# Fused two-layer transformer: one pool of four PSUM banks, softmax sums on TensorE, padded shift transposes, another order

**Profiler page.** How to read it: one execution, slowest core, us unless ns; L and a number is a source line. 1 busy time by engine, 2 the same in 40 slices (tenths; PEclk the granted TensorE clock), 3 DMA queues, 4 the chain that set the end, 5 groups by cost and what they waited for, 6 DMA issues and landing times.

```text
span 511.4 us, 8754 instructions; the slowest of 8 cores (499.4 to 511.4 us)
## 1 busy us (share of the span) xinstructions
PE 434.3 (85%) x3056; PEld 342.1 (67%) x3056; DVE 363.5 (71%) x748; ACT 269.5 (53%) x548; POOL 193.5 (38%) x175
## 2 busy tenths in 40 slices
PE   1189899888588889867999989999989999859996
PEld 1169788755465565536898778757878665549884
DVE  0669899885988677688776758685667787465555
ACT  8224453772226565525666478672546655517762
POOL 2405542342311675644216641025443554522430
PEclk9989899986676799986999989989989898978999
DMA  7774655743493160022777625595265440004651
GB/s 187 219 199 135 178 146 190 205 128 100 125 232 74 50 165 3 2 81 81 208 211 238 166 89 142 183 191 127 63 166 139 135 93 1 3 1 109 222 182 36
DMA packets 33410, 66.51 MB, mean 130 GB/s; under 512 B 3690, under 2 KB 3690, under 8 KB 33368
## 3 DMA queue, kind: packets, MB, share of 16 engines
q1 hardware_dynamic: 33368, 65.97, 46.7%
HBM read 59.35 MB, written 6.60 MB: 129 GB/s over the span
## 4 chain that ended last, share of the span: by engine, by line
PE 60%; DVE 20%; issue 5%; ACT 5%; POOL 4%; DMA 3%; SPq 1%; DVEq 0%; ACTq 0%; POOLq 0%
PE wk L64 6%; PE ps_s L761 6%; PE wk L65 6%; PE wk L66 6%; PE ps_o L780 5%; PE ps_max L731 5%; PE ps_o L798 3%; DVE sb_raw L845 3%; PE wk L663 3%; ACT sb_pt L1134 3%; DMA sb_res<-x 2%; PE ps_max L64 2%; PE ps_max L65 2%; PE ps_max L66 2%; DVE sb_w_lo_parts L850 2%
## 5 line engine op out<-in xcount | busy, mean ns | idle before, releaser
L1191 POOL TENSOR_TENSOR sb_w_lo_parts<-sb_raw,sb_w_hi_parts 128x512 fp32r<-128x512 f32 x54 | 74.1, 1382 | 96.4 <-ACT sb_w_hi_parts L1048 96.4
L1134 ACT ACTIVATE sb_pt<-ps_s 125x448 f32<-125x448 f32 (+1 forms) x128 | 63.9, 541 | 49.8 <-PE ps_s L761 44.7
L972 DVE TENSOR_REDUCE sb_mx<-ps_max 112x1 f32<-112x376 f32 x128 | 65.5, 545 | 26.0 <-PE ps_max L731 23.1
L1048 ACT ACTIVATE sb_w_hi_parts<-sb_raw 128x512 fp32r<-128x512 f32 x112 | 65.8, 623 | 26.9 <-DMA sb_raw<-main 13.5
L761 PE MATMUL ps_s<-sb_qst,sb_kstc 98*125 98x224 f32 (+1 forms) x256 | 50.9, 313 | 6.6 <-ACT sb_pt L1134 4.3
L850 DVE TENSOR_TENSOR sb_w_lo_parts<-sb_raw,sb_w_hi_parts 128x512 fp32r<-128x512 f32 x58 | 48.2, 858 | 11.5 <-ACT sb_w_hi_parts L1048 10.3
L761 PEld LDWEIGHTS ps_s<-sb_qst,sb_kstc 98*125 98x125 f32 (+1 forms) x256 | 39.3, 203 | 21.4 <-ACT sb_pt L1134 9.3
L731 PE MATMUL ps_max<-sb_kstc,sb_qst 96*112 96x376 f32 x128 | 46.1, 403 | 8.3 <-DVE sb_mx L972 5.8
L845 DVE CUSTOM_DVE_ANT_0 sb_raw<-sb_raw,sb_cond_row 128x512 f32<-128x512 f32 x48 | 37.8, 816 | 3.6 <-DMA sb_raw<-main 3.5
L994 DVE RECIPROCAL sb_xm<-ps_o 128x224 f32<-128x224 f32 x16 | 24.9, 1556 | 18.5 <-PE ps_o L798 18.5
L731 PEld LDWEIGHTS ps_max<-sb_kstc,sb_qst 96*112 96x112 f32 x128 | 22.6, 190 | 22.9 <-issue 17.4
(11 more groups left out here) (147 smaller groups left out, 1184.2 us busy)
## 6 DMA issues: line engine op xcount, KB each, us to landing
sb_raw<-main SPq DMA_DIRECT2D x160, 256.0 KB, 3.5
sb_kstc<-kflat SPq DMA_DIRECT2D x24, 375.0 KB, 7.4
kflat<-sb_srck SPq DMA_DIRECT2D x8, 750.0 KB, 5.0
sb_craw<-ctxw SPq DMA_DIRECT2D x16, 256.0 KB, 5.0
sb_ctx_raw<-ctx SPq DMA_DIRECT2D x2, 672.0 KB
sb_row_bias<-rows SPq DMA_DIRECT2D x4, 224.0 KB, 4.5
sb_res<-x SPq DMA_DIRECT2D x1, 448.0 KB, 12.1
out<-sb_res SPq DMA_DIRECT2D x2, 224.0 KB, 2.3
```

The lines of the kernel that those rows point to most:

```text
L972: dve.tensor_reduce(mx2[:, u // 4, u // 2 % 2, u % 2:u % 2 + 1], ps_max[0:TP, b, 0:HALF], AX.X, ALU.max).then_inc(s.max_free, 1)
L1048: act.activation(split_chunk(c)[0], raw[:, i % RAW, :], ACT.Copy).then_inc(s.w_hi, 1)
L1134: act.activation(probs(p, g, c)[:, j, :, :], ps_s[0:kp, nth[e] % 2, 0:2 * N].rearrange("p (a n) -> p a n", a=2), ACT.Exp, scale=SCALE).the ...
L1191: pool.tensor_tensor(lo, raw[:, i % RAW, :], f32(hi), ALU.subtract).then_inc(s.w_lo_pool, 1)
```

**Timings so far.**

| | before |
|---|---|
| median of three runs | 512.68 us |
| the profiled execution | 513.85 us, span of its slowest core 511.4 us |
| TensorE (PE) busy | 434.3 us, 85% |
| VectorE (DVE) busy | 363.5 us, 71% |
| ScalarE (ACT) busy | 269.5 us, 53% |
| GpSimd (POOL) busy | 193.5 us, 38%, of it 51.0 us in 24 additions of `e` (L1221, L1224, L1226) |
| shift transposes (L747) | 128, mean 220 ns, 11.7 us in all |
| mean granted TensorE clock by core | 0.908 (slowest core) to 0.936 (fastest core, span 499.4 us) |
| chain that ended last | PE 60%, DVE 20%, issue 5%, ACT 5%, POOL 4%, DMA 3% |

**Computes.**

```python
# per core: x (224, 512), ctx (750, 512), cond (512); 16 heads of 32; two layers, all float32
def layer(x, ctx, cond):
    n = ln(x) * (1 + scale0) + shift0             # scale/shift: products of cond
    q, k, v = split(n @ Wqkv)                     # layer 0: rope on q and k; layer 1: biases
    x = x + [gate *] softmax(q @ k.T / sqrt(32)) @ v @ Wo      # self-attention, 224 keys
    q = (ln(x) [* (1 + scale1) + shift1]) @ Wq
    k, v = [ln](ctx) @ Wk, [ln](ctx) @ Wv         # layer 1 normalizes ctx
    x = x + softmax(q @ k.T / sqrt(32)) @ v @ Wo2              # cross-attention, 750 keys
    h = gelu((ln(x) * (1 + scale2) + shift2) @ W1)             # 2048 wide
    return x + [gate *] (h @ W2)                  # [..]: layer 1 only
out = layer1(layer0(x))
```

**Modification.**

1. `wk` has four banks, used by the projections and by the maxima, the bank least recently given out first; `ps_max` is gone. In the feed-forward two of the four hold the output.
2. Values and sums have a bank each. The sums of a key tile are computed with its values, in `a`; `z` and `e` are gone. The feed-forward's first product rotates over four banks instead of three.
3. A shift transpose has 98 columns of weights, of which 96 are zero, and writes 98 rows instead of 2.
4. `ORDER` and the lists that give the subtraction of each low part to VectorE or GpSimd are new; three more kinds of low part can go to either engine. The ctx weights have two raw buffers instead of three, and another order.

```diff
-CRAW, CSLOTS = 3, 5
+CRAW, CSLOTS = 2, 5
-WORK_BANKS, MAX_BANKS = 3, 2
+WORK_BANKS, Y_BANKS = 4, (2, 3)
...
-lXXXnCCwlnXXXCwwwwTwCXXCVVwwWwxxwKKffCwHKhhVfHZKwwwwwVkkkhfHkHZfwwhfwmmVkkhwVCmmtwwkwwfmKwssCCmvwwwtKHKsLkhfHskkmhkatwWm
+CXXXXXXXllnnCwwwTwwCCXwwwWxxKKwwHCCwKHwKZwwfCVVwVfwhfhHKHkkZKkkhffwwwwVkkhmmHHhVkmmwwkfwwwwttVCCsZhCfsfKsmmwwwvtWmwskHkm
...
-PPVPPPPVPPVPPVPVPVPVPVPPPPVPVPPVPPVVVVVPVVVVPVPVPPVVPPPVPPPPVVPVVVPVVVVPPPPPPVVPVVPPVPVVVVVVVPPVVVPPPPVVVVPVVVVV
-CTX_LO_ENGINES = "PPVPVPPPPPPPPPPP"
+    w="PVPVVPVPVVVVVPPPPPVVPPPPPPPVPPPVPPVVPVVPPVVVPVPPVPPPPVVVPPPPPVVVPVVPVPPVVVVVPPPPPPPVVPPPVVVPVVVVVVPVPPVPPPPPPPVP",
+    cw="PVVVVVPVVPPPPPPV",
+    hc="VVVPVPPVPVVPPPPP",
+    x="PPVVPVPPPVVV",
+    d="VVVPVPPVPVPVPPVP",
...
-                self.banks[e] = [(used + i) % WORK_BANKS for i in range(wide)]
+                self.banks[e] = [b for b in oldest if not (in_ffn and b in Y_BANKS)][:wide]
...
-        ps_max = psum("ps_max", [P, MAX_BANKS, 512])
-        ps_o_all = psum("ps_o", [P, 512])
-        ps_o, ps_sum = ps_o_all[:, 0:N], ps_o_all[:, N:2 * N]
-        ps_u = [ps_s[:, 0, 0:N], ps_s[:, 1, 0:N], ps_o]
-        ps_y = ps_max[:, 0:TT]
+        ps_o_all = psum("ps_o", [P, 2, 512])
+        ps_o, ps_sum = ps_o_all[:, 0, 0:N], ps_o_all[:, 1, 0:N]
+        ps_u = [ps_s[:, 0, 0:N], ps_s[:, 1, 0:N], ps_o, ps_sum]
+        ps_y = wk[:, Y_BANKS[0]:Y_BANKS[0] + TT]
...
-                            mm = pe.matmul(to[STACK:STACKM, c0:c0 + TP], mhl[:, j, q, :], ident_bf[0:TP, 0:TP], start=True, stop=True)
+                            mm = pe.matmul(to[0:STACKM, c0:c0 + TP], mhl[:, j, q, :], ident_bf[0:TP, 0:TP], start=True, stop=True)
...
                     for k in range(2):
+                        kt = 2 * c + k
                         for j in range(HG):
-                            kt, h = 2 * c + k, g * HG + j
-                            mm = pe.matmul(ps_o[HD * j:HD * (j + 1), 0:N], vals[0:kp, kt, HD * h:HD * (h + 1)], probs(p, g, c)[:, j, k, :],
-                                           start=(kt == 0), stop=(kt == tiles - 1))
+                            h = g * HG + j
+                            pe.matmul(ps_o[HD * j:HD * (j + 1), 0:N], vals[0:kp, kt, HD * h:HD * (h + 1)], probs(p, g, c)[:, j, k, :],
+                                      start=(kt == 0), stop=(kt == tiles - 1))
+                        for j in range(HG):
+                            mm = pe.matmul(ps_sum[HD * j:HD * (j + 1), 0:N], ones[0:kp, 0:HD], probs(p, g, c)[:, j, k, :], start=(kt == 0), stop=(kt == tiles - 1))
                     mm.then_inc(s.av_done, 1)
```

More of the change, by code:

```diff
@@ L95, in ctx_stream @@
     return [c for layer in range(2) for c in
-            [("fc", layer, 0)] + [("vc", layer, k) for k in range(KT)] + [("fc", layer, g) for g in range(1, NG)]]
+            [("fc", layer, 0), ("fc", layer, 1)] + [("vc", layer, k) for k in range(KT)] + [("fc", layer, 2), ("fc", layer, 3)]]
 MAIN, CTX = main_stream(), ctx_stream()
@@ L120 @@
[L120 to L124, removed]
@@ new lines @@
+ssmmhsmmshmassmmmtswwmskmmaLsmmtsmksCmsmmmaossmdmmmssCCaammssmmmsskktmtmmmssmmmmssmaossmmsmmdsammssmtsAsasstassssssoassd
+BXXXssaaoXydywwwwwrrKllnnHXxxbXXXwuwwuwuwwuDwwDDwwuwuwwwuwDwwwDwKuwwKDDwuuwwDDwwHuwwwwKWuuDDDwwwwwwuuuwwDDDwDrrCwZwVllnn
+wxxVwwwffhhHwfCfkkhkkhHfwwmmwwfKtZkkkmmshkhftmsmmmwwsswwkkkktfmthhmsswwmmvwttgwwswwwaosWkkkkdssmmmwmaowssHtwwVtssadssKoa
+dyodbyrrVVllLLnnxxwwVCwffhhHZKkkkwwwmmmmmfmmmmKmtHHmmmmssmmkfmtmmmssmmmssmmsmsmahmmssmmmstskLbamtmmssmkmmssmmasostmssmhm
+asmsdZmmmsmskastLmmksswwmmmmsmaossmmmmssatssdmmmmsmsaatssgossssssassssaadyodywwwrrllnnxxbwuuuwwwDDwuwuuwDuwwDDwwuwwDwwuw
@@ L138, in events_by_kind @@
+DuDDwwwuwwuwDuDDwwuuuDwwDDDrr
+"""
+LO_ENGINES = dict(
+    w="PVPVVPVPVVVVVPPPPPVVPPPPPPPVPPPVPPVVPVVPPVVVPVPPVPPPPVVVPPPPPVVVPVVPVPPVVVVVPPPPPPPVVPPPVVVPVVVVVVPVPPVPPPPPPPVP",
[3 more added lines that the diff above has]
+    d="VVVPVPPVPVPVPPVP",
+)
 def events_by_kind():
@@ L156, in events_by_kind, with lo_signal @@
         s=[e + (j,) for e in ctx_tiles for j in range(HG)], a=ctx_tiles,
-        e=[e for e in ctx_tiles if e[0] in cross and e[2] < CT // 2 - 1], z=groups, o=groups, d=groups,
+        o=groups, d=groups,
         y=[(p, part) for p in attention for part in range(2)], r=tiles, u=slices, dn=slices)
     return {kind: [(kind,) + e for e in es] for kind, es in rest.items()}
+LO_EVENTS = {kind: [e for e in es if kind != "w" or MAIN[e[1]][0] not in ("mod", "gate")] for kind, es in events_by_kind().items() if kind in LO_ENGINES}
+LO_ON_POOL = {e: letter == "P" for kind, es in LO_EVENTS.items() for e, letter in zip(es, LO_ENGINES[kind], strict=True)}
+LO_SIGNALS = dict(w="w_lo", cw="c_lo", x="x_lo", d="a_lo", hc="fc_lo")
+def lo_signal(e):
+    return LO_SIGNALS[e[0]] + ("_pool" if LO_ON_POOL[e] else "_dve")
 def make_schedule():
@@ L230, in __init__ @@
         self.fc_hi = new("fc_hi")
-        self.fc_lo = new("fc_lo")
+        self.fc_lo_pool = new("fc_lo_pool")
+        self.fc_lo_dve = new("fc_lo_dve")
         self.rows_done = new("rows_done")
@@ L245, in __init__ @@
         self.av_done = new("av_done")
-        self.e_added = new("e_added")
-        self.sum_full = new("sum_full")
         self.a_rec = new("a_rec")
@@ L251, in __init__ @@
         self.a_hi = new("a_hi")
-        self.a_lo = new("a_lo")
+        self.a_lo_pool = new("a_lo_pool")
+        self.a_lo_dve = new("a_lo_dve")
         self.u_full = new("u_full")
@@ L284, in counts @@
             return dict(mod_done=1)
-        return {"w_hi": 1, "w_lo_pool" if lo_on_pool(c) else "w_lo_dve": 1}
+        return {"w_hi": 1, lo_signal(e): 1}
     if kind == "cw":
-        return {"c_hi": 1, "c_lo_pool" if ctx_lo_on_pool(e[1]) else "c_lo_dve": 1}
-    if kind in ("f", "h", "fc", "hc", "rb", "y", "r", "o", "m", "x"):
+        return {"c_hi": 1, lo_signal(e): 1}
+    if kind == "hc":
+        return {"fc_hi": 1, lo_signal(e): 1}
+    if kind == "d":
+        return {"a_hi": 1, lo_signal(e): 1}
+    if kind in ("f", "h", "fc", "rb", "y", "r", "o", "m", "x"):
         p = e[1]
-        layer = p if kind in ("fc", "hc") else p // 3
+        layer = p if kind == "fc" else p // 3
     if kind == "f":
@@ L306, in counts @@
     if kind == "x":
-        return {"x_full": 1, "x_mod": 2, "x_hi": 2, ("x_lo_pool", "x_lo_dve")[e[2]]: 2}
+        return {"x_full": 1, "x_mod": 2, "x_hi": 2, lo_signal(e): 2}
     if kind == "o":
@@ L313, in counts @@
         ctx=dict(ctx_full=1, ctx_hi=1, ctx_lo=1),
-        h=dict(f_hi=1, f_lo=1), hc=dict(fc_hi=1, fc_lo=1), k=dict(k_full=1, k_out=1), v=dict(rows_done=TT * KT, v_out=TT),
+        h=dict(f_hi=1, f_lo=1), k=dict(k_full=1, k_out=1), v=dict(rows_done=TT * KT, v_out=TT),
         vc=dict(vc_full=1, vc_out=1), t=dict(shift_full=1, shift_free=1), s=dict(s_full=1, s_free=1), a=dict(av_done=1),
-        d=dict(a_hi=1, a_lo=1), u=dict(u_full=1, g_flat=1, g_hi=1, g_lo=1), dn=dict(dn_done=TT),
-        e=dict(e_added=2 if e[-1] else 1), z=dict(sum_full=1), kw={}, kf={},
+        u=dict(u_full=1, g_flat=1, g_hi=1, g_lo=1), dn=dict(dn_done=TT),
+        kw={}, kf={},
     )[kind]
@@ L327, in __init__ @@
         self.nth, seen = {}, {}
-        self.banks, self.held_by, last, used = {}, {}, {}, 0
+        self.banks, self.held_by, last = {}, {}, {}
+        oldest, in_ffn = list(range(WORK_BANKS)), False
         for e in self.events:
@@ L335, in __init__ @@
             seen[group] = self.nth[e] + 1
-            if e[0] in ("x", "ctx", "f", "fc", "k", "t", "v", "vc", "gate") or (e[0] == "y" and e[2] == 0):
+            if e[0] == "dn" and e[2] == 0:
+                in_ffn = True
+                self.banks[e] = list(Y_BANKS)
+            elif e[0] in ("x", "ctx", "f", "fc", "k", "t", "v", "vc", "gate", "m") or (e[0] == "y" and e[2] == 0):
                 wide = 2 if e[0] in ("v", "y") else 1
-                self.banks[e] = [(used + i) % WORK_BANKS for i in range(wide)]
+                self.banks[e] = [b for b in oldest if not (in_ffn and b in Y_BANKS)][:wide]
+            elif e[0] == "r" and e[1] % 3 == 2 and e[2] == TT - 1:
+                in_ffn = False
+            if e in self.banks:
                 self.held_by[e] = [last.get(b) for b in self.banks[e]]
@@ L341, in __init__ @@
                     last[b] = (e, i)
-                used += wide
+                    oldest.remove(b)
+                    oldest.append(b)
         self.before, prior = {}, {}
@@ L368, in ago, with lo_ready @@
             return b[-n] if len(b) >= n else None
+        def lo_ready(e, i=None):
+            name = lo_signal(e)
+            sem = dict(w_lo_pool=s.w_lo_pool, w_lo_dve=s.w_lo_dve, c_lo_pool=s.c_lo_pool, c_lo_dve=s.c_lo_dve, x_lo_pool=s.x_lo_pool, x_lo_dve=s.x_lo_dve,
+                       a_lo_pool=s.a_lo_pool, a_lo_dve=s.a_lo_dve, fc_lo_pool=s.fc_lo_pool, fc_lo_dve=s.fc_lo_dve)[name]
+            return sem, at(name, e, i)
         def sb(name, shape, dt=F32):
@@ L454, in chunk_ready @@
         def chunk_ready(c):
```

(95 more changed lines are left out.)

42 lines of the change are left out of this document (13 added, 29 removed).

**Forecast.** TensorE was taken to bound the attention phases. From 512.7 us, 6.3 were added for sums and 4 (banks), 5 (order) and 3 (clock) subtracted, giving 507 us, range 495 to 519 us.

**Effect.** Change in run time: -8.0%.

The changed kernel takes 472.55 us (median of four runs); the kernel before takes 512.36 us beside it. The ratio is 0.9203, with a 95% interval of 0.9158 to 0.9248, so the change is worth about 40 us. In some executions of a kernel the cores of one die run at a lower clock and the time is some per cent longer; the ratios leave these executions out, the medians do not. The profiled execution took 472.68 us, and its slowest core spans 470.9 us.

What follows compares the result with a forecast made beforehand.

Steps and rivals of the forecast that it cites:

- GpSimd's additions to be off the path: GpSimd's 24 additions: 51.0 us of work, but TensorE waited for them only 0.2 us, so removing them was counted as no gain.
- the maxima's two banks: Maxima waited 5.8 us for VectorE to free one of two banks; four shared banks and a new order save perhaps 4 us.
- 5 us for the order: At the start and between phases: waits of 13.0 us for low parts and 13.1 us for normalized rows; 5 us saved for both.
- 3 us for the clock: TensorE ran at about half clock in two 10 us stretches; fuller transposes and fewer pauses save an estimated 3 us.
- 96 added sum matmuls: Cross-attention sums take 24 matmuls a group instead of 12; 96 more over eight groups at 0.066 us add about 6.3 us.
- The padded transposes: Shift transposes stream as many columns as before, so nothing was counted for them in time.
- The way to the other side: Sums cost their full 6.3 us, phase handovers stay, shared banks tie projections to the maxima's reduction: 518 us; slower chance 0.26.

**Why the prediction was wrong.**

The main cause of the gain is a new order of the events together with two changes of structure that it relies on: four PSUM banks shared by the maxima and the projections, and row sums made by TensorE with the values instead of GpSimd's additions. The new order with the old structure takes 552.7 us, the new structure with the old order 521.9 us, and both 472.6 us, against 512.4 us before. In the changed kernel, splitting the four banks into two for projections and two for maxima costs 81 us (553.8 us), and bringing GpSimd's additions back costs 34 us (506.5 us), or about 24 us with a better place for the sums (496.4 us).

These are prices within one order, the one that came with the shared banks and the sums on TensorE. No run has an order made anew for the additions or for split banks, so how much a good order could do without either change is not shown.

- The prediction took GpSimd's additions to be off the path, since TensorE waited for them only 0.2 us, and counted nothing for their removal. This step failed, and it is one of the large ones. The 0.2 us were the wait under the old order. Under the new order the additions cost 24 to 34 us. Part is direct waiting (TensorE stood 12.7 us before the sums), part is buffers of exponentials held until the additions or the sums are done (ScalarE waited 17.1 us for that, and 14.0 us once the sums were moved back), and part is VectorE, which was busy 14.9 us longer. A subtraction of four elements took 1.92 us instead of 0.18 while an addition of 2.08 us ran on GpSimd, and TensorE waited 2.77 us for it. The Trainium skill, SBUF — State Buffer, section Summary: rules for kernel authors, says that when a VectorE instruction has two SBUF inputs and GpSimd reads SBUF, the second one to issue blocks fully until the first finishes; the trace agrees, since the subtraction ended at 409.06 us and the addition at 409.03.

- The prediction priced the maxima's two banks at their 5.8 us of waiting, and four shared ones at 4 us saved. This step failed in size, and it is another large one. The waits for maxima did fall from 5.8 to 0.4 us. But the same order, sums and number of banks with no sharing take 81 us more, and with three banks for projections, two for maxima and the additions on GpSimd the order takes 552.7 us, against 506.5 us with those additions and the shared banks. With two banks for the maxima TensorE can be at most two ahead of VectorE, and reductions of maxima in a row take 0.55 to 0.56 us each; with the shared banks it can be further ahead, and they take 0.47 us. The Trainium skill, Perfetto Trace Analysis, section Matmuls, says that independent groups should rotate through different banks so that the reading of one overlaps the matmuls of the next. The groups rotate in all these kernels, so the runs do not test that rule; what they show is the price of the rotation's width under this order, 472.6 us with four banks common to both users and 553.8 us with two for each.

- The prediction counted 5 us for the order, at the start and between phases. Too small. The wait for the context's low parts fell from 13.0 to 2.0 us and the first phase became 11.3 us shorter, with 6.5 us less of TensorE's idle time in it. The waits for normalized rows between phases did not fall (13.1 to 14.5 us). A large part of the gain came inside the attention phases, which the prediction did not count: cross-attention of layer 1 went from 95.5 to 79.1 us, some 7 us of that by matmuls moved to earlier phases, with TensorE idle for 4.2 us of it instead of 8.6.

- The prediction counted 3 us for the clock, from fuller transposes and fewer pauses. Mis-sized, and the third large one. The mean granted clock of the profiled slowest core rose from 0.908 to 0.947. If a mean of 0.908 is a mixture of 1 and 0.5, the engine spent 0.184 of 511.4 us, 94 us, at the lower level (1.2 GHz), and 0.106 of 470.9 us, 50 us, now. At half speed each of the 44 us less loses at most half its work, so the clock accounts for up to 22 us of the 40 by this estimate. It fits that TensorE's busy time fell by 14.9 us though 192 records were added. The fuller transposes have no part in it: with them narrow again the clock stayed. That fewer pauses raised it is likely but not shown. In cross-attention of layer 1 TensorE's busy share rose from 91% to 95% and the clock from 0.94 to 1.00, but over whole kernels the two do not go together: the new order with the old structure had a busy share of 84% and a clock of 0.829, the kernel with the banks split two and two 82% and 0.902.

- The prediction counted 96 added sum matmuls of 0.066 us, 6.3 us. Mis-sized, with two errors against each other. The 0.066 us is per record of the trace, and the trace records each of these float32 matmuls as two, so the count is 192 (3,248 records in the changed kernel against 3,056). In the changed kernel eight records of sums add 0.38 us to the stream, 0.047 us each, and over the whole of cross-attention of layer 1 values and sums take 20.24 us for 384 records, 0.053 us each. That makes 9 to 10 us. It is the price of the sums on TensorE, and the 34 us that they avoid are net of it.

- The padded transposes were to cost nothing in time. This held. With the transposes narrow again the kernel took 472.5 us, with granted clocks of 0.944 to 0.965, against 472.6 us and 0.947 to 0.962.

- The way to the other side, 518 us, is not the sum of its parts: 6.3 us on top of 512.7 with nothing saved are 519.0 us, and with the clock's 3 us still saved 516.0 us.

The common error is that every gain was priced by a wait in the trace of the old order. Those waits say what is left to gain with that order; they don't say what another order can do once a bank or an engine no longer ties it. How much of the order's share belongs to the sequence of the events, and how much to the new choice of engine for the low parts, was not separated.

**What to carry to other kernels.**

Where a fixed order has been fitted to its buffers and engines, the resource that limits it can show no large wait: here 0.2 us before the sums and 5.8 us before the maxima stood for tens of microseconds under another order. Price a change that frees a resource and reorders the work by how far ahead the bound engine may run, and test the parts crosswise, since one part alone can lose 41 us and the other 10.6 us of what together gains 40. Read such a test by idle and busy time apart: of the 38.6 us by which the new order with the old structure lengthened the slowest core's span, 10.2 us were idle time and 28.4 us were the same 3,056 matmul records taking longer, at a clock of 0.829 instead of 0.908. Keep large two-input GpSimd instructions away from stretches in which VectorE makes short results that TensorE waits for.

**What the runs showed that was not expected.**

- A VectorE subtraction of 112x4 elements took up to 2.01 us while an addition of 125x896 elements ran on GpSimd, and 0.178 us in the median. A type conversion of the same size, which has one input, took 2.09 us at most in the kernel before, from 164.76 to 166.85 us beside an addition on GpSimd from 164.71 to 166.81, and 0.79 us at most in the changed one.
- Values and sums as alternating groups of eight recorded matmuls 32 columns wide run at 0.047 us each where they are closest, and at 0.053 us over cross-attention of layer 1 at a clock of 1.00, against 0.066 us in the kernel before at 0.94. Part of the difference is the clock.
- A bf16 transpose with 98 columns of weights takes as long as one with two: mean 218 ns after, 220 ns before.
